# Products with U moved ahead of the graph hops, in a kernel of a graph network

### What does this kernel compute?

```python
S = S + jnp.eye(n, dtype=X.dtype)
R = S / jnp.clip(S.sum(axis=1, keepdims=True), 1e-12)
Xf, Xa = (X, X)
for s in range(STEPS):                      # two steps
    A = _adj_from_feats(Xa, W1, W2, W3)     # softmax over the largest logits, mass 0.9
    Xf = R @ Xf
    Xa = A @ Xa
    Z = Z + (Xf @ U1s[s] + Xa @ U2s[s])
Y = X + Z
return (Y - mu) * jax.lax.rsqrt(var + LN_EPS) * gamma + beta
```

### What does the change do?

Z is written as R(X U1_0 + R(X U1_1)) + Xa1 U2_0 + A(Xa1 U2_1). The factor stages multiply each turned tile by two of the U besides making keys and queries, with one accumulator (PSUM bank) for each product. One product gives queries' and keys' factors together, and a second, by two stacked identity matrices, doubles the keys. The first factor stage splits X U1_1 into bf16 parts for the hops and stores X U1_0 and the rows raised by beta; the second stores X + Xa1 U2_0 and keeps Xa1 U2_1 on chip for the second selection stage, so that the stage no longer loads Xa1 there. In the first hop, X U1_0 is added by one more product with a diagonal matrix of row sums, which ScalarE makes. One stage at the end adds base, hops and attended rows, normalises twice and multiplies by the weight.

```diff
@@ logit_factors @@
-def logit_factors(nc, k, s, kH, kL, Xa, W1, W2, W3, q_rows):
+def logit_factors(nc, k, s, kH, kL, Xa, W1, W2, W3, q_rows, U_out, U_on, out_rows, beta, raised):
...
+        psKQ, psK, psR, psOut, psOn = [ctx.enter_context(nc.psum_tensor(f"lf{s}_ps{what}", [P, 512], F32))
+                                      for what in ("KQ", "K", "R", "Out", "On")]
...
+            load(0)
+            for n, W in enumerate((W3, W1)):
+                sp.dma_start(w31[:, :, n, :], in_blocks(W)).then_inc(w_in, 16)
+                sp.dma_start(w2[DA:P, n, :], W2).then_inc(w_in, 16)
+            sp.dma_start(u_out[:], in_blocks(U_out)).then_inc(u_in, 16)
+            sp.dma_start(u_on[:], in_blocks(U_on)).then_inc(u_in, 16)
+            for t in range(1, RING):
+                load(t)
+            if s == 0:
+                sp.dma_start(br[:], beta.partition_broadcast(P)).then_inc(beta_in, 16)
+            for t in range(NT):
+                if t + RING < NT:
+                    load(t + RING)
+                sp.wait_ge(out_kept, t + 1)
+                sp.dma_start(tile_rows(out_rows, t), kept_out[t % RING][:]).then_inc(out_stored[t % RING], 16)
+                if s == 0:
+                    sp.wait_ge(up_ready, t + 1)
+                    sp.dma_start(tile_rows(raised, t), up[t % RING][:]).then_inc(up_stored[t % RING], 16)
...
+            turn(0)
+            for t in range(NT):
+                u = t % SLOTS
+                if t + 1 < NT:
+                    turn(t + 1)
+                if t == 0:
+                    pe.wait_ge(w_in, 64)
+                pe.wait_ge(xT_ready, t + 1)
+                if t:
+                    pe.wait_ge(kq_kept, t)
+                for f in range(FT):
+                    last = nc.tensor.matmul(psKQ[:, 0:P], w31[:, f, :, :].rearrange("p n a -> p (n a)"), xT[u][:, f, :],
+                                            start=f == 0, stop=f == FT - 1)
+                last.then_inc(kq_summed, 1)
+                if t == 0:
+                    pe.wait_ge(u_in, 32)
+                else:
+                    pe.wait_ge(out_kept, t)
+                project_tile(nc, psOut[:], xT[u], u_out).then_inc(out_summed, 1)
+                pe.wait_ge(kq_kept, t + 1)
+                if t == 0:
+                    pe.wait_ge(twice_ready, 2)
+                else:
+                    pe.wait_ge(k_split, t)
+                    pe.wait_ge(q2_ready, t)
+                nc.tensor.matmul(psK[:, 0:P], twice[:].rearrange("p n a -> p (n a)"), kq[u][0:DA, :], start=True,
+                                 stop=True).then_inc(k_summed, 1)
+                nc.tensor.matmul(psR[:, 0:P], w2[DA:P, :, :].rearrange("p n a -> p (n a)"), kq[u][DA:P, :], start=True,
+                                 stop=True).then_inc(q2_summed, 1)
+                if t:
+                    pe.wait_ge(on_kept, t)
+                project_tile(nc, psOn[:], xT[u], u_on).then_inc(on_summed, 1)
...
+            copy_turned(0)
+            for t in range(NT):
+                if t + 1 < NT:
+                    copy_turned(t + 1)
+                act.wait_ge(kq_summed, t + 1)
+                if t >= SLOTS:
+                    act.wait_ge(q2_summed, t - SLOTS + 1)
+                nc.scalar.copy(kq[t % SLOTS][:], psKQ[:, 0:P]).then_inc(kq_kept, 1)
+                if s == 0:
+                    act.wait_ge(out_summed, t + 1)
+                    if t >= RING:
+                        act.wait_ge(out_stored[t % RING], 16 * (t // RING))
+                    nc.scalar.copy(kept_out[t % RING][:], psOut[:]).then_inc(out_kept, 1)
+                    act.wait_ge(on_summed, t + 1)
+                    nc.scalar.copy(k.X3[:, t, 0, :], psOn[:]).then_inc(on_cast, 1)
+                else:
+                    act.wait_ge(out_kept, t + 1)
+                    act.wait_ge(on_summed, t + 1)
+                    nc.scalar.copy(k.X[:, t, :], psOn[:]).then_inc(on_kept, 1)
...
+                dve.wait_ge(k_summed, t + 1)
+                ch.link(copied_by_vector(nc, kH[:, at], psK[:, 0:P]))
+                nc.vector.tensor_tensor(kL[:, at], psK[:, 0:P], kH[:, at].bitcast(F32), ALU.subtract).then_inc(k_split, 1)
+                dve.wait_ge(q2_summed, t + 1)
+                ch.link(copied_by_vector(nc, q2[:, at], psR[:, 0:P]))
+                nc.vector.tensor_tensor(q2[DA:P, at], psR[DA:P, 0:P], q2[DA:P, at].bitcast(F32),
+                                        ALU.subtract).then_inc(q2_ready, 1)
+                if s == 0:
+                    if t == 0:
+                        dve.wait_ge(beta_in, 16)
+                    if t >= RING:
+                        dve.wait_ge(up_stored[t % RING], 16 * (t // RING))
+                    nc.vector.tensor_tensor(up[t % RING][:], k.X[:, t, :], br[:], ALU.add).then_inc(up_ready, 1)
+                    dve.wait_ge(on_cast, t + 1)
+                    left = rest[t % SLOTS][:]
+                    nc.vector.tensor_tensor(left, psOn[:], k.X3[:, t, 0, :], ALU.subtract).then_inc(on_kept, 1)
+                    dve.wait_ge(on_kept, t + 1)
+                    ch.link(copied_by_vector(nc, k.X3[:, t, 1, :], left))
+                    ch.add(nc.vector.tensor_tensor(k.X3[:, t, 2, :], left, k.X3[:, t, 1, :], ALU.subtract))
+                else:
+                    dve.wait_ge(out_summed, t + 1)
+                    if t >= RING:
+                        dve.wait_ge(out_stored[t % RING], 16 * (t // RING))
+                    nc.vector.tensor_tensor(kept_out[t % RING][:], psOut[:], k.X[:, t, :], ALU.add).then_inc(out_kept, 1)
...
@@ first_nucleus_step, gpsimd @@
-                rows, parts = k.X[:, t, :], k.X3[:, t, :, :]
-                ch.link(nc.gpsimd.tensor_copy(parts[:, 0, :], rows))
-                ch.link(nc.gpsimd.tensor_tensor(part_rest[:], rows, parts[:, 0, :], ALU.subtract))
-                ch.link(nc.gpsimd.tensor_copy(parts[:, 1, :], part_rest[:]))
-                ch.link(nc.gpsimd.tensor_tensor(parts[:, 2, :], part_rest[:], parts[:, 1, :], ALU.subtract))
@@ second_nucleus_step @@
             def store_hop(m):
-                store(tile_rows(Xf[1 + m // NT], m % NT), hop_out(m))
+                if m + 2 < NT:
+                    load_addend(m + 2)
                 if m < NT:
                     sp.wait_ge(parts_ready, m + 1)
-                    sp.dma_start(Xf1_parts[m * P:(m + 1) * P, :, :], parts[:]).then_inc(parts_stored, 16)
+                    sp.dma_start(hop_parts[m * P:(m + 1) * P, :, :], parts[:]).then_inc(parts_stored, 16)
+                else:
+                    store(tile_rows(hop_sums_out, m - NT), hop_out(m))
             def load_parts():
...
-                                                stop=j == NT - 1 and n == PARTS - 1)
+                                                stop=m >= NT and j == NT - 1 and n == PARTS - 1)
+                if m < NT:
+                    pe.wait_ge(addend_in[m % 2], 16 * (m // 2 + 1))
+                    pe.wait_ge(diagonal_ready, m + 1)
+                    last = nc.tensor.matmul(out, diagonal[:], addend[m % 2][:], start=False, stop=True)
                 last.then_inc(out_summed, 1)
...
+                if m + 1 < NT:
+                    make_diagonal(m + 1)
+            def make_diagonal(m):
+                nc.scalar.activation(diagonal[:], k.ident[:], ACT.Copy,
+                                     scale=k.rowsum[:, m:m + 1]).then_inc(diagonal_ready, 1)
...
@@ combine_steps and support give way to one stage @@
-def combine_steps(nc, k, x2, Xf, Xa, U1, U2, gamma, beta, x3):
-def support(nc, k, x3, weight):
+def combine_and_support(nc, k, raised, base, hops, attended, gamma, weight, x3):
...
+            def load(t):
+                u = t % RING
+                if t >= RING:
+                    sp.wait_ge(var_ready[1], t - RING + 1)
+                for rows, buf in ((base, b_rows), (hops, h_rows), (raised, x_rows), (attended, a_rows)):
+                    sp.dma_start(buf[u][:], tile_rows(rows, t)).then_inc(tile_in[u], 16)
+            load(0)
             sp.dma_start(gr[:], gamma.partition_broadcast(P)).then_inc(rows_in, 16)
+            load(1)
+            sp.dma_start(w[:], in_blocks(weight)).then_inc(w_in, 16)
+            for t in range(2, RING):
+                load(t)
+            for t in range(NT):
+                if t + RING < NT:
+                    load(t + RING)
                 sp.wait_ge(x3_ready, t + 1)
+                sp.dma_start(tile_rows(x3, t), x3_rows[t % RING][:]).then_inc(x3_out[t % RING], 16)
...
+        @block.gpsimd
+        def _(pool):
+            for t in range(NT):
+                u = t % RING
+                pool.wait_ge(tile_in[u], 64 * (t // RING + 1))
+                if t >= RING:
+                    pool.wait_ge(x3_ready, t - RING + 1)
+                nc.gpsimd.tensor_tensor(y[u][:], b_rows[u][:], h_rows[u][:], ALU.add).then_inc(added, 1)
+        @block.vector
+        def _(dve):
+            ch = Chain(dve, vec)
+            def spread(t, n):
```

(220 more changed lines are left out.)

188 lines of the change are left out of this document (56 added, 132 removed).

### What did one profiled run look like?

How to read it: one execution, slowest core, us unless ns; L and a number is a source line. 1 busy time by engine, 2 the same in 40 slices (tenths; PEclk the granted TensorE clock), 3 DMA queues, 4 the chain that set the end, 5 groups by cost and what they waited for, 6 DMA issues and landing times. The chain is left out here.

```text
span 2744.7 us, 33965 instructions
## 1 busy us (share of the span) xinstructions
PE 2411.0 (88%) x12871; PEld 1577.1 (57%) x12912; DVE 1674.6 (61%) x2337; ACT 1273.8 (46%) x1684; POOL 372.5 (14%) x297
## 2 busy tenths in 40 slices
PE   8789599999669997699987899876999989998899
PEld 4568599999347786355546444433444444444477
DVE  6920499996572343566522899999998802333145
ACT  5620699995240231222221738888987112332142
POOL 0000033333037000122110242230000000000000
PEclk9899899999999999799998999988999999999999
DMA  8040222220145022000003011130000014332212
GB/s 310 15 190 1 82 83 83 86 81 27 57 143 186 16 81 87 32 16 20 19 29 132 34 43 39 39 121 16 22 16 20 20 41 151 92 95 73 80 39 88
DMA packets 84067, 192.53 MB, mean 70 GB/s; under 512 B 11968, under 2 KB 16064, under 8 KB 79552
## 3 DMA queue, kind: packets, MB, share of 16 engines
q1 hardware_dynamic: 81616, 186.38, 19.6%
q10 hardware_dynamic: 2304, 4.20, 0.4%
HBM read 135.50 MB, written 55.05 MB: 69 GB/s over the span
## 5 line engine op out<-in xcount | busy, mean ns | idle before, releaser
L599 PE MATMUL hd_ps<-hd_V,hd_B 128*128 128x198 bf16 x4096 | 359.3, 249 | 33.2 <-DVE hd_B L555 33.2
L599 PEld LDWEIGHTS hd_ps<-hd_V,hd_B 128*128 128x128 fp8e4 x4096 | 356.0, 98 | 36.6 <-DVE hd_B L555 20.7
L613 ACT ACTIVATE hd_B<-hd_s1b,steep_s 128x2048 fp8e4<-128x2048 f32 x176 | 334.8, 1988 | 30.7 <-PE hd_ps L599 27.6
L1595 PE MATMUL n_banks<-X,AT 128*128 128x512 bf16 x1504 | 334.2, 379 | 1.2
L1612 PE MATMUL n_banks<-X,n_WT 128*128 128x512 f32 x512 | 246.3, 632 | 30.0 <-ACT n_WT L1709 30.0
L1595 PEld LDWEIGHTS n_banks<-X,AT 128*128 128x128 fp8e4 x1536 | 150.4, 98 | 182.1 <-issue 1.3
L153 PE MATMUL cs_psY<-cs_w,cs_xT 128*128 128x512 f32 x512 | 234.2, 601 | 15.7 <-ACT cs_xT L2080 11.3
L1324 PE MATMUL n_banks<-X,n_WT 128*128 128x512 f32 x512 | 231.1, 599 | 7.0 <-ACT n_WT L1363 7.0
L572 DVE TENSOR_SCALAR hd_B<-hd_s1b,minus_s 128x2048 fp8e4<-128x2048 f32 x80 | 146.5, 1896 | 141.3 <-DMA hd_s1b<-s_rows 141.3
L487 PE MATMUL lo_ps<-lo_V,AT 128*128 128x264 bf16 x1536 | 183.0, 282 | 24.3 <-DVE lo_V L452 12.3
L1612 PEld LDWEIGHTS n_banks<-X,n_WT 128*128 128x128 f32 x512 | 100.1, 204 | 144.1 <-issue 121.4
(11 more groups left out here) (260 smaller groups left out, 3482.7 us busy)
## 6 DMA issues: line engine op xcount, KB each, us to landing
raw<-in_adjT SPq DMA_DIRECT2D x16, 1024.0 KB, 6.1
hd_s1b<-s_rows SPq DMA_DIRECT2D x16, 1024.0 KB, 6.5
ns_raw<-in_adj SPq DMA_DIRECT2D x64, 256.0 KB, 3.0
values<-lo_V SPq DMA_DIRECT2D x16, 792.0 KB, 11.5
hd_V<-values SPq DMA_DIRECT2D x16, 792.0 KB, 4.4
l_rows<-x SPq DMA_DIRECT2D x32, 256.0 KB, 2.6
Xf<-n_obuf SPq DMA_DIRECT2D x32, 256.0 KB, 2.0
cs_in<-Xf SPq DMA_DIRECT2D x32, 256.0 KB, 2.8
```

The source lines that it names most:

```text
L599: last = nc.tensor.matmul(ps[q][:, i // 2, (i % 2) * PARTS * BOTH:(i % 2 + 1) * PARTS * BOTH], B[h % 2][:, j, (q * QT + i) * P:(q * QT + i ...
L613: last = nc.scalar.activation(B[h % 2][:, j, :], s1b[h % 2][:], ACT.Sigmoid, bias=gat.steep_s2[:, j, h:h + 1], scale=STEEP, saturate=False)
L1595: last = nc.tensor.matmul(out, k.AT[:, j, node * P:(node + 1) * P], k.X3[:, j, n, :], start=False, stop=j == NT - 1 and n == PARTS - 1)
```

### How long did it take before?

| | |
|---|---|
| median of 3 runs | 2758.93 us (2756.55 to 2761.59) |
| the profiled execution's own time | 2746.53 us |
| its span | 2744.7 us |
| TensorE busy | 2411.0 us (88%) |
| VectorE busy | 1674.6 us (61%) |
| ScalarE busy | 1273.8 us (46%) |
| GpSimd busy | 372.5 us (14%) |
| mean granted TensorE clock | 0.951 |

### What was expected?

Products on TensorE bound the old end, VectorE the new one. From 2758.9 us, 249 saved there, 175 added in the factor stages and 6 in the second selection step gave 2691; predicted 2692 us, range 2668 to 2730.

### Did it help?

New time over old: 0.9726, so faster.

The kernel takes 2681.37 us (median of 4 runs, 2678.9 to 2683.34) where the one before takes 2758.29 us: a ratio of 0.9726 (95% interval 0.9709 to 0.9743), 77 us less. The profiled execution took 2683.34 us, with a span of 2681.6 us and a mean granted clock of 0.944.

What follows compares the result with a forecast made beforehand.

Steps and rivals of the forecast that it cites:

- The end, 249 us saved: Combining stage and the stage after it, 360 us together: forecast at 111 us with VectorE setting the pace, 249 us saved.
- the sum: Stage-by-stage total for the whole kernel: 2758.9 - 249 + 175 + 6 = 2691 us.
- A tile: One of sixteen tiles in the end stage: 5.7 us, about 5 us of VectorE's work plus 0.7 us allowed for GpSimd.
- Filling and draining: Start and finish of the end stage: 20 us on top of sixteen tiles.
- GpSimd's interference: End stage: VectorE's passes slowed while GpSimd adds beside it, allowed for with 0.7 us a tile.
- The factor stages, 175 us added: Both factor stages, 67.2 and 68.0 us before, were put at 310 us together with the moved products: 175 us added.
- the shared product to save 35: Factor stages: one product for keys and queries saves about 1.1 us a tile, 35 us.
- waits of some 25 us: Factor stages: existing waits of some 25 us would be partly filled by the moved products.
- The second selection step, 6 us added: Sixteen diagonal products there, about 1 us each, partly within TensorE's 38.6 us of waits for VectorE: 6 us charged.

### Why was the prediction right, and what it had not seen?

The main cause of the 77 us is not the move of the products, which makes up most of the change. Nearly half of them come from making keys and queries with one product (the shared product, four TensorE products less for each tile and step), which is worth 36 to 37 us: added to a kernel with the fused end it took the time from 2730.6 to 2694.5 us, and taken out of the changed kernel it brought the time from 2681.4 to 2718.5 us. The other half is moving and fusing together: that last kernel, with the products moved and the last product drawn into the end stage (fused) but keys and queries made apart, was 39 us under the 2757.6 us of before.

Step by step from 2758 us: drawing the last product into the end stage, which was written out of its loop for it, took the kernel to 2731 us (27 us); the shared product took that to 2694 us (36 us); moving all 64 tile products with U from the end into the factor stages, with the end stage's passes arranged anew around what is left, took that to 2681 us (13 us).

**The time and the range held.** 2692 us was predicted, with 2668 to 2730; 2681 us was measured. The prediction had added up stages: 249 us saved at the end, 175 added in the factor stages, 6 added in the second selection step.

**The end, 249 us saved by the sum because VectorE and no longer TensorE would set its pace: right.** It fell from 360.1 to 106.1 us, by 254, and VectorE is busy for 77.0 of the 82.5 us between its first pass and the last stored row. The 111 us that were forecast for it came so near to 106 partly because two errors cancel. A tile had been put at 5.7 us; rows left every 5.2 us over the first ten tiles and every 4.6 us over all sixteen. Filling and draining had been put at 20 us and took about 37 (23.8 us until the first rows were stored, 12.9 after the last). GpSimd's interference had been put at 0.7 us a tile and costs some 0.3 us.

**The factor stages, 175 us added because TensorE would set them: right, 181 measured.** TensorE is busy for 145 of 160 us in each. The products were to cost 224 us, the shared product to save 35, and waits of some 25 us to be partly filled. With keys and queries apart TensorE's busy time in the two stages grew by 222 us (104.7 to 327.0), and the shared product took 38 us of that off again. The waits were hardly filled: TensorE stood idle for 33 us in the two stages before and for 30 after.

**The second selection step, 6 us added for products with a diagonal matrix, which were to run partly in TensorE's waits: the mechanism is seen, the size is not settled.** These products kept TensorE busy for 16 us. In the three profiles of kernels that have them, TensorE waits for VectorE's weights for 23 to 28 us, and in the four of kernels that have not, 33 to 39 us; its waits for ScalarE's copies are 32 to 36 us against 28 to 32. The step took 758 to 763 us with them and 754 to 761 without, means 5 us apart, which is no more than the spread between profiles.

**The sum forecast 67 us less, the timed runs show 77, and the stage times do not hold the difference.** The two profiles differ by 63 us and not 77, since the profiled execution of before took 2746.5 us where its timed runs took 2758. A kernel that differs from the one before only in its end stage (the last product drawn in) reaches that stage in its profile 13.9 us later (2272.15 against 2258.29 us). The stage times of one profile are good to about that much in sum, so the forecast is nearer to the profiles than to the timed runs.

**What the sum hid.** It booked one large saving (the end) against one large cost (the factor stages) and so made the moved products look like the gain. Against the kernel with the fused end and the shared product but the products with U still at the end, moving them grows the factor stages by 213.4 us (105.8 to 319.2) and shrinks the end by 226.5 us (332.6 to 106.1). So 64 products cost 3.3 us each in the new place and gave 3.5 us in the old. In the old end stage one product with its turn-around followed the next every 3.87 us, and a product's eight records came every 0.43 us, 3.44 us; the 64 turn-arounds that fall away are thus worth some 27 us (an estimate). TensorE's busy time agrees: over the three stages it falls by 28.5 us (384.9 to 356.4). Its idle time rises by 15.4 us (53.5 to 68.9), because VectorE's work, which the products had hidden, now sets the end. What is left is 13 us.

**Moving needs the fused end.** With the products moved and the keys shared but the last product in a stage of its own, the kernel took 2744.75 us, 13 us under before. The shared product is in that and is worth 36 us elsewhere, which puts moving without fusing at about 23 us of loss (an estimate from these two differences; that pair alone was not run). The 95 us of normalising then stand bare, and the 76 us of the last product behind them. Fusing took 63 us off once the products had left the end. While they were there it took off 27 us at most, since TensorE's 11.3 us of waits that went with the loop are in that figure.

### What carries over to other kernels?

When work moves from one stage to another and the same engine sets both, expect only the difference: here 213 us paid for 227 saved. Look in such a change for what takes instructions off that engine, such as one product for two narrow results, and time it alone. A move can uncover work of another engine that the moved work had hidden, so plan what will fill the place that it leaves: here the last product, and moving and fusing together were worth 39 us, where moving alone would have lost some 23 by the estimate above. And when an edit needs a loop written out, time the loop written out by itself, or its gain goes to the wrong cause.

### What did the runs show of the hardware?

The doubling of the keys costs TensorE nearly nothing. Its product contracts over partitions 0 to 63 and the queries' small product over 64 to 127, and the two run side by side. From the order of time in a factor stage of the changed kernel (start, length in us):

```profile
1115.31 0.37 PE L1134 MATMUL lf_psK<-lf_kq,lf_twice 64*128 64x128 f32 x1
1115.32 0.18 PEld L1136 LDWEIGHTS lf_psR<-lf_kq,lf_w 64*128 64x128 f32 x1
1115.32 0.37 PE L1136 MATMUL lf_psR<-lf_kq,lf_w 64*128 64x128 f32 x1
...
1115.53 0.27 PE L1134 MATMUL lf_psK<-lf_kq,lf_twice 64*128 64x128 f32 x1
1115.53 0.27 PE L1136 MATMUL lf_psR<-lf_kq,lf_w 64*128 64x128 f32 x1
```

The two start within 0.01 us of each other, in both of their records, and the next product starts 0.42 us after them; behind the queries' small product alone, in the kernel with keys and queries apart, it starts after 0.41 us (1113.57 to 1113.98). The Trainium skill, "TensorE: Matmul & The Clock Gate", section "Packing small matmuls — row/col tiling", says that products in different row groups of the array overlap and start some 4 ns apart. The trace agrees that they overlap, for fp32 with 64 rows each; its steps of 10 ns are too coarse for the 4.

ScalarE's table loads went with the loop. The old end stage, a hardware loop, loaded a table twice in nearly every turn; written out, with square roots and copies still taking turns, it loads one. No run shows why. These are the loads in the end stage of the kernel before, and then in that of the kernel with only the last product drawn in, which was written out:

```profile
L2080 ACT ACT_TABLE_LOAD x15 | 19.2, 1283 | 4.6 <-PE cs_psT L146 3.3
L2085 ACT ACT_TABLE_LOAD x15 | 19.2, 1283 | 0.3
```

```profile
L2101 ACT ACT_TABLE_LOAD x1 | 1.3, 1283 | 0.0
```

That is 38.4 us of ScalarE's time against 1.3. TensorE set the old stage, but the loads do not look free there. From the order of time in the kernel before, a table load between ScalarE's square root and its copies, and TensorE waiting for the copy:

```profile
2349.57 1.28 ACT L2080 ACT_TABLE_LOAD   x1
2350.86 1.07 ACT L2080 COPY cs_xT<-cs_psT 128x512 f32<-128x512 f32 x2
2351.50 3.70 PE L153 MATMUL cs_psY<-cs_w,cs_xT 128*128 128x512 f32 x8 [0.81 <-ACT cs_xT L2080]
```

There are 14 such waits, 11.3 us, each with a table load in front of the copy, and none in the kernel that was written out. That the loads make the waits is read from this order; no run changed the loads alone.
